# GpSimd column sums and roots, a single load queue, and a longer warm-up of TensorE in an attention layer with residual and norm

## The edit

- GpSimd, which did nothing, gets a stream of its own: three `partition_all_reduce` sums (q.bk, the bias row, the row sums) and the four inverse roots as a power of -0.5. TensorE's sums over ones (2 + 2 matmuls of 512 columns and 4 of one column) are gone, and so are ScalarE's roots and VectorE's Newton steps. Epsilon enters as a third tuple of the batch statistics. VectorE picks each row's own sum out of the reduced row with the identity.
- The first part of Wq is loaded by SyncE's queue behind the first part of x, no longer by ScalarE's. VectorE rounds all four parts of Wq, before it was one.
- The splits of Wk and of Q are interleaved on ScalarE and VectorE.
- The warm-up is two matmuls on a constant tile, then ten on a tile of changing numbers that a scan on VectorE makes.
- The output parts come in another order, and the last quarter is scaled and stored in two halves, by two queues.

```diff
-WARM_UP = 10
-R_AT = (2, 2)
+WARM_FLAT, WARM_UP = 2, 10
...
-OUT_PARTS = [(0, WHOLE, 7), (1, WHOLE, 1), (3, HALVES[0], 6), (2, WHOLE, 5), (3, HALVES[1], 0)]
+OUT_PARTS = [(0, WHOLE, 7), (1, WHOLE, 1), (2, WHOLE, 6), (3, HALVES[0], 5), (3, HALVES[1], 0)]
...
             sp.dma_start(xt_s[:, 0], xw[0][:, 0:ROWS]).then_inc(xt0_in, 16)
+            sp.dma_start(wq_s[:, 0], xw[0][:, ROWS:]).then_inc(wq0_in, 16)
...
-            pe.wait_ge(ones_done, 1)
+            ones = nc.const_aps.tensor(1.0, [P, P], F32)
+            for _ in range(WARM_FLAT):
+                pe.matmul(bank[:, 0, 0:P], ones, ones, start=True, stop=True)
+            pe.wait_ge(noise_set, 2)
             for _ in range(WARM_UP):
-                pe.matmul(bank[:, 0, 0:P], ones[:], ones[:], start=True, stop=True)
+                pe.matmul(bank[:, 0, 0:P], noise[:], noise[:], start=True, stop=True)
...
-            pe.wait_ge(summed, len(VALUE_UNITS) - 1)
-            for g in range(G):
-                mm = pe.matmul(bank[:, SUM_BANK, g:g + 1], sums[:, 0, cols(g)], ones[:, 0:1], start=True, stop=True,
-                               skip_group_check=True)
-            mm.then_inc(row_sums, 1)
...
-            act.dma_start(wq_s[:, 0], xw[0][:, ROWS:]).then_inc(wq0_in, 16)
...
-                act.activation(wq_h[:, c], wq_s[:, c], ACT.Copy).then_inc(wq_hi, 1)
...
+            round_wk(0)
+            round_wk(1)
+            act.wait_ge(bias_in, 16)
+            round_q(0)
+            round_wk(2)
+            round_q(1)
+            round_wk(3)
+            round_q(2)
+            round_q(3)
...
-            act.wait_ge(q_bk_done, C)
-            act.activation(q_bk_h[:], q_bk[:, C - 1], ACT.Copy).then_inc(q_bk_hi, 1)
-            act.wait_ge(r_mm, 1)
-            act.activation(r_rows[:], bank[:, 7], ACT.Copy).then_inc(r_done, 1)
             seed(0)
...
+            act.wait_ge(scaled, 2)
+            act.dma_start(out_t[:, G - 1, HALVES[1]], y[:, G - 1, HALVES[1]]).then_inc(last_stored, 16)
...
+        @block.gpsimd
+        def _(pool):
+            pool.wait_ge(wq_lo, C - 1)
+            pool.memset(minus_half[:], -0.5).then_inc(half_set, 1)
+            pool.wait_ge(q_bk_done, C)
+            pool.partition_all_reduce(r_rows[:], q_bk[:, C - 1], P, ADD_PARTITIONS).then_inc(r_done, 1)
+            pool.wait_ge(vb_part, C + 1)
+            pool.partition_all_reduce(vb_rows[:], vb[:], P, ADD_PARTITIONS).then_inc(vb_spread, 1)
+            pool.wait_ge(summed, len(VALUE_UNITS) - 1)
+            pool.partition_all_reduce(row_sum, sums[:, 0], P, ADD_PARTITIONS).then_inc(row_sums, 1)
+            pool.wait_ge(half_set, 1)
+            for g in range(G):
+                one = slice(g, g + 1)
+                pool.wait_ge(var_ready, g + 1)
+                pool.tensor_tensor(rs[:, one], mean_var[:, g, 1:2], minus_half[:, one], ALU.pow).then_inc(root_done, 1)
+                if g < G - 1:
+                    pool.wait_ge(root_done, g + 1)
+                    pool.tensor_scalar(shift[:, one], mean_var[:, g, 0:1], rs[:, one], -1.0, ALU.mult,
+                                       ALU.mult).then_inc(shift_ready, 1)
...
+            dve.memset(ratio[:], -0.97).then_inc(noise_set, 1)
+            dve.wait_ge(noise_set, 1)
+            dve.tensor_tensor_scan(noise[:], ratio[:], ratio[:], 0.37, ALU.mult, ALU.add).then_inc(noise_set, 1)
...
+                dve.wait_ge(*((wq0_in, 16) if c == 0 else (xw_in[c - 1], 16)))
+                dve.tensor_copy(wq_h[:, c], wq_s[:, c]).then_inc(wq_hi, 1)
...
+            dve.wait_ge(row_sums, 1)
+            row_sum_g = row_sum.rearrange("p (g k) -> p g k", k=P)
+            dve.tensor_tensor(row_sum_g, row_sum_g, ident[:].unsqueeze(1).broadcast_to([P, G, P]),
+                              ALU.mult).then_inc(own_sums, 1)
+            dve.wait_ge(own_sums, 1)
+            dve.tensor_reduce(rinv[:], row_sum_g, AX.X, ALU.add).then_inc(own_sums, 1)
+            dve.wait_ge(own_sums, 2)
+            dve.reciprocal(rinv[:], rinv[:]).then_inc(rinv_done, 1)
...
+            dve.wait_ge(root_done, G)
+            for half in HALVES:
+                dve.tensor_scalar(y[:, G - 1, half], y[:, G - 1, half], mean_var[:, G - 1, 0:1], rs[:, G - 1:G],
+                                  ALU.subtract, ALU.mult).then_inc(scaled, 1)
```

More of the change, by code:

```diff
@@ L21 @@
 F32R = mybir.dt.float32r
+ADD_PARTITIONS = bass.bass_isa.ReduceOp.add
 CORES = 8
@@ L64 @@
 O_BANKS = (0, 2, 3, 4)
-BIAS_BANK, SUM_BANK = 5, 6
 WHOLE, HALVES = slice(0, D), (slice(0, D // 2), slice(D // 2, D))
-OUT_PARTS = [(0, WHOLE, 7), (1, WHOLE, 1), (3, HALVES[0], 6), (2, WHOLE, 5), (3, HALVES[1], 0)]
-STAT_SLOTS = (0, 1, 3, 2, 4)
+OUT_PARTS = [(0, WHOLE, 7), (1, WHOLE, 1), (2, WHOLE, 6), (3, HALVES[0], 5), (3, HALVES[1], 0)]
+STATS, EPS_TUPLE = 6, 3
+STAT_WIDTH = 2 * STATS + EPS_TUPLE
+EPS_AT = (STATS, STATS, STATS, 2 * STATS)
 WVM_SPLITS = {3: 1, 12: 2, 13: 3}
-BM_UNIT, ROW_HI_UNIT, ROW_LO_UNIT, X_UNIT = 3, 4, 5, 8
-ROW_SPREAD_TILE = 11
+BM_UNIT, X_UNIT = 3, 8
 def gnn_attention(nc, xw, x, adj, Wk, Wv, WmT, keyT, value, biases, bm, ident_in, out):
@@ L94, in gnn_attention @@
         ident = sb("ident", [P])
-        ones = sb("ones", [P])
-        ones_r = sb("ones_r", [P], F32R)
+        ratio, noise = sb("ratio", [P]), sb("noise", [P])
         bias_c = sb("bias_c", [3, C])
@@ L101, in gnn_attention @@
         rinv = sb("rinv", [G])
[L102 to L106, removed]
+        stats, mean_var = sb("stats", [G, STAT_WIDTH]), sb("mean_var", [G, 2])
+        minus_half, rs, shift = (sb(n, [G]) for n in ("minus_half", "rs", "shift"))
         raw = [sb(f"raw{k}", [PIECES, W]) for k in range(SLOTS)]
@@ L140, in gnn_attention @@
         wm_l = sb("wm_l", [C, D], F32R)
-        vb = sb("vb", [D])
-        vb_h, vb_l = sb("vb_h", [D], F32R), sb("vb_l", [D], F32R)
+        vb, vb_rows = sb("vb", [D]), sb("vb_rows", [D])
+        row_sum = sums[:, 1]
         t_s = sb("t_s", [KT, ROWS])
@@ L177, in gnn_attention @@
         summed, row_sums, rinv_done = sem("summed"), sem("row_sums"), sem("rinv_done")
+        own_sums = sem("own_sums")
         o_done, o_hi, o_lo = sem("o_done"), sem("o_hi"), sem("o_lo")
         projected, y_done, stats_done = sem("projected"), sem("y_done"), sem("stats_done")
-        var_ready, dev_done = sem("var_ready"), sem("dev_done")
-        root_op = [sem(f"root_op{g}") for g in range(G)]
-        shift_ready = sem("shift_ready")
+        var_ready, half_set, eps_set = sem("var_ready"), sem("half_set"), sem("eps_set")
+        root_done, shift_ready = sem("root_done"), sem("shift_ready")
         scaled, normed = sem("scaled"), sem("normed")
@@ L246, in _ @@
                 load_block(item)
-            for g in range(G):
-                sp.wait_ge(*((scaled, 1) if g == G - 1 else (normed, g + 1)))
+            for g in range(G - 1):
+                sp.wait_ge(normed, g + 1)
                 sp.dma_start(out_t[:, g], y[:, g]).then_inc(out_stored, 16)
+            sp.wait_ge(scaled, 1)
+            sp.dma_start(out_t[:, G - 1, HALVES[0]], y[:, G - 1, HALVES[0]]).then_inc(out_stored, 16)
             sp.wait_ge(out_stored, 16 * G)
+            sp.wait_ge(last_stored, 16)
         @block.tensor
@@ L297, in _ @@
                 for d in range(C):
[L298 to L304, removed]
                     mm = times(bank[:, d], (wk_h[:, o, cols(d)], wk_l[:, o, cols(d)]),
@@ L354, in _ @@
                 v_h, v_l = parts(V0 + j)
[L355 to L363, removed]
                 if kt in VALUE_FIRST:
@@ L430, in _, with round_wk, round_q @@
                 act.activation(xt_h[:, c], xt_s[:, c], ACT.Copy).then_inc(xt_hi, 1)
-                act.activation(wq_h[:, c], wq_s[:, c], ACT.Copy).then_inc(wq_hi, 1)
-            for o in range(C):
+            def round_wk(o):
                 act.wait_ge(wk_in[o], 16)
                 act.activation(wk_h[:, o], wk_s[:, o], ACT.Copy).then_inc(wk_hi, 1)
-            act.wait_ge(bias_in, 16)
-            for o in range(C):
+            def round_q(o):
                 act.wait_ge(q_done, o + 1)
                 act.activation(q_h[:, o], bank[:, 4 + o], ACT.Identity, bias=bias_c[:, 0, o:o + 1]).then_inc(q_hi, 1)
+            round_wk(0)
[7 more added lines that the diff above has]
+            round_q(3)
             for item in range(WM):
@@ L499, in _ @@
                     split_wvm(WVM_SPLITS[w])
[L500 to L505, removed]
             for d in range(C):
@@ L534, in split_pieces @@
                 minus_hi(lo_part[:, two], raw[k][:, two], hi_part[:, two]).then_inc(piece_lo, 1)
[L536 to L540, removed]
             for c in range(C):
+                dve.wait_ge(*((wq0_in, 16) if c == 0 else (xw_in[c - 1], 16)))
+                dve.tensor_copy(wq_h[:, c], wq_s[:, c]).then_inc(wq_hi, 1)
                 dve.wait_ge(xt_hi, c + 1)
                 minus_hi(xt_l[:, c], xt_s[:, c], xt_h[:, c]).then_inc(xt_lo, 1)
-                dve.wait_ge(*((wq0_hi, 1) if c == 0 else (wq_hi, c)))
```

(85 more changed lines are left out.)

31 lines of the change are left out of this document (7 added, 24 removed).

## The computation

```python
def _layernorm(x, axis=-1, eps=1e-05):
    m = jnp.mean(x, axis=axis, keepdims=True)
    v = jnp.var(x, axis=axis, keepdims=True)
    return (x - m) / jnp.sqrt(v + eps)
...
        q = query @ Wq.T + bq
        k = key @ Wk.T + bk
        v = value @ Wv.T + bv
        scale = q.shape[0] ** 0.5
        scores = jnp.einsum('nd,md->nm', q, k) / scale
        adj_scores = scores * adj_matrix
        adj_scores = jnp.where(jnp.abs(adj_scores) < 1e-05, -1000000000.0, adj_scores)
        prob = jax.nn.softmax(adj_scores, axis=-1)
        x = jnp.einsum('nm,md->nd', prob, v)
        return x @ Wm.T + bm
    x = _layernorm(x + _L0_gnn_ref(x, ...), axis=-1)
```

## Where the time went without the edit

| | before |
|---|---|
| time, median of 3 | 237.48 us |
| time of the profiled execution | 238.88 us |
| span of the profiled (slowest) core, core 2 | 237.1 us |
| spans of cores 0 to 7 | 234.6, 234.5, 237.1, 233.7, 234.1, 235.6, 234.0, 235.9 us |
| TensorE matmul busy | 228.4 us (96%), 1012 instructions |
| VectorE busy | 191.3 us (81%) |
| ScalarE busy | 123.3 us (52%) |
| GpSimd busy | 0.2 us |
| chain of waits, by engine | PE 94%, DMA 3%, DVE 2% |
| first Q matmul starts, cores 0, 3, 5, 7 | 6.97, 4.91, 7.27, 7.69 us |

### One profiled run, no edit

The page is one execution under the profiler, slowest core; times in us unless marked ns, Lnnn a source line. Parts: engine busy times, 40 slices in busy tenths (PEclk is TensorE's granted clock), DMA queues, the critical chain, the costliest instruction groups (busy, mean ns, idle before and its releaser), DMA issues.

```text
span 237.1 us, 2583 instructions; the slowest of 8 cores (233.7 to 237.1 us)
## 1 busy us (share of the span) xinstructions
PE 228.4 (96%) x1012; PEld 189.7 (80%) x1012; DVE 191.3 (81%) x223; ACT 123.3 (52%) x143; POOL 0.2 (0%) x4
## 2 busy tenths in 40 slices
PE   7799999999999999999999999999999999999990
PEld 7588888888888888888888888888888888888880
DVE  0775886979179999988898999987999999752584
ACT  2656686853145775663332955554555565343132
POOL 0000000000000000000000000000000000000000
PEclk9999999999999999999999999999999999999998
DMA  6999955000999885582401842404040000000022
GB/s 135 304 349 294 336 189 177 0 3 4 319 304 323 310 324 192 176 273 86 175 0 4 295 147 88 174 2 180 3 176 0 0 3 0 0 1 0 3 85 92
DMA packets 10286, 32.75 MB, mean 138 GB/s; under 512 B 801, under 2 KB 929, under 8 KB 8226
## 3 DMA queue, kind: packets, MB, share of 16 engines
q1 hardware_dynamic: 10130, 32.32, 40.4%
q10 hardware_dynamic: 144, 0.26, 0.3%
HBM read 31.53 MB, written 1.05 MB: 137 GB/s over the span
## 4 chain that ended last, share of the span: by engine, by line
PE 94%; DMA 3%; DVE 2%; ACT 0%; issue 0%
PE bank L258 29%; PE bank L260 29%; PE bank L259 29%; DMA xw_s<-xw_in 3%; PE bank L276 2%; PE bank L280 1%; PE bank L284 1%; DVE y L717 1%; DVE stats L723 0%; PE bank L382 0%; ACT xt_h L427 0%; DVE y L790 0%; PE bank L344 0%; PE bank L338 0%; DVE nt L743 0%
## 5 line engine op out<-in xcount | busy, mean ns | idle before, releaser
L260 PE MATMUL bank<-p_h,lo 128*128 128x512 f32 x128 | 49.9, 390 | 0.0
L258 PE MATMUL bank<-p_h,hi 128*128 128x512 f32 x128 | 49.9, 389 | 0.0
L258 PE MATMUL bank<-qp_h,hi 128*128 128x512 f32 x128 | 49.8, 389 | 0.0
L260 PE MATMUL bank<-qp_h,lo 128*128 128x512 f32 x128 | 49.8, 389 | 0.0
L259 PE MATMUL bank<-p_l,hi 128*128 128x512 f32 x128 | 49.8, 389 | 0.0
L259 PE MATMUL bank<-qp_l,hi 128*128 128x512 f32 x128 | 49.8, 389 | 0.0
L527 DVE TENSOR_TENSOR lo<-raw,hi 128x1024 fp32r<-128x1024 f32 x34 | 41.2, 1217 | 0.1
L409 ACT ACTIVATE hi<-raw 128x1024 fp32r<-128x1024 f32 x34 | 35.2, 1045 | 5.2 <-DMA raw<-keyT_in 5.2
L463 ACT ACTIVATE mag<-t_s 128x1024 f32<-128x1024 f32 (+1 forms) x17 | 17.2, 1012 | 34.1 <-DVE t_s L585 34.1
L479 ACT ACTIVATE p_h<-t_s 128x1024 fp32r<-128x1024 f32 (+1 forms) x17 | 17.2, 1010 | 32.8 <-PE bank L260 32.8
L585 DVE TENSOR_TENSOR t_s<-bank,adj_s 128x1024 f32<-128x1024 f32 (+1 forms) x17 | 19.7, 1158 | 10.8 <-DMA adj_s<-adj_in 6.6
(11 more groups left out here) (107 smaller groups left out, 241.0 us busy)
## 6 DMA issues: line engine op xcount, KB each, us to landing
raw<-keyT_in SPq DMA_DIRECT2D x8, 1024.0 KB, 11.4
adj_s<-adj_in SPq DMA_DIRECT2D x8, 1024.0 KB, 8.7
raw<-value_in SPq DMA_DIRECT2D x8, 1024.0 KB, 5.4
xw_s<-xw_in SPq DMA_DIRECT2D x3, 512.0 KB, 8.1
wk_s<-Wk_in SPq DMA_DIRECT2D x4, 256.0 KB, 9.7
raw<-WmT_in SPq DMA_DIRECT2D x1, 1024.0 KB, 18.1
raw<-Wv_in SPq DMA_DIRECT2D x1, 1024.0 KB, 7.3
y<-x_in SPq DMA_DIRECT2D x1, 1024.0 KB, 6.5
```

Of the source, the lines that this page charges most:

```text
L258: pe.matmul(dst, ah, bh, start=start, stop=False, skip_group_check=True)
L260: return pe.matmul(dst, al, bh, start=False, stop=stop, skip_group_check=True)
```

## Timing with the edit

The kernel now needs 1.2% less time.

The changed kernel takes 234.64 us (median of 4 runs, 234.55 to 234.70) against 237.38 us before (median of 4, 237.06 to 237.75). The ratio is 0.9879, 95% interval 0.9862 to 0.9897: 2.7 us less. Runs in which a whole die ran slower are left out of every comparison here.

A forecast was written before the change was run, and what follows sets the result against it. TensorE was taken to bound the kernel, running without a gap from first Q matmul to last matmul, with only the tail following. 237.5 - 1.9 - 0.6 - 1.2 + 0.4 = 234.2 us, range 232.5 to 237.3 us.

The forecast's parts named there:

- TensorE's sums over ones: On TensorE's path: eight short instructions of 0.95 us and four matmuls of 512 columns go, together 1.9 us less.
- The tail: After the residual add: without the Newton steps and with halves stored as they finish, 0.6 us less.
- The clock: At the first Q matmuls: earlier, longer warming with changing numbers has the clock up more often, 1.2 us less.
- Loading by one queue and rounding Wq on VectorE: Ahead of the first matmul: counted as nothing, since the bytes ahead of it stay the same.
- GpSimd's sums: Before the first score matmul and before the output projection: first and last sums both nearly fit, costing 0.4 us in all.
- the budget: From q_bk's end at 26.1 us to the first score matmul, less other work: the first sum may take 3.9 us unpunished.

## Looking back

### Why the prediction was right, and where it missed

Direction and size held: 234.2 us was forecast, with a range of 232.5 to 237.3 us, and 234.64 us was measured. That the sum came so near is in part luck, since its terms missed in both directions. Ahead of the first score matmul the terms came to a gain of about 1.4 us, and the slowest core gained about 0.8 us (its span fell from 235.7 to 232.8 us in the median, of which 2.1 us lie behind that matmul); behind it they came to 1.8 us, and every core gained about 2.1 us.

**The main cause.** It is the stretch from the first score matmul to the end. Behind the first score matmul a core takes 202.1 to 202.6 us instead of 204.4 us (204.35 to 204.5), with the full change as with the end of the change alone: about 2.1 us of the 2.7 us, on every core. About 1.4 us of that is TensorE's time that went (0.95 us for the eight short instructions against ones, 0.45 us for two matmuls of 512 columns), which agrees with the 1.37 us by which the stretch up to the last residual add shrank. The other 0.7 us (0.9 us on the slowest core) is the tail. A run bears this out. With all of the new start undone and only the end of the change kept (GpSimd summing the bias row and the row sums and taking the roots, the new order of the last rows, two half stores), the median of all core spans fell from 234.3 to 232.25 us, and the kernel took 234.89 us, 0.9874 of before, interval 0.9842 to 0.9907. The full change measured 0.9879, interval 0.9862 to 0.9897, with a median core of 232.4 us.

**TensorE's sums over ones, forecast 1.9 us.** The times of the instructions were right, but 0.45 us of them (the sum of q.bk) never reached the end: they stood where TensorE now waits for others. The term that arrived is 1.4 us.

**The tail, forecast 0.6 us.** It measured 0.88 us on the slowest cores (5.73 to 4.85 us from the residual add to the end) and 0.7 us between the medians of the eight cores (5.8 to 5.0 us), and mostly for a reason that the forecast did not have. The roots on GpSimd and the halves together save 0.15 us up to the last scaling (2.75 to 2.60 us): the power takes 0.55 us plus the way there and back, and two scalings of half a row group cost 0.73 us where one of a whole one took 0.55 us. The store gives the rest, 0.73 us on the slowest cores and 0.6 us between the medians. Before, two stores of 256 KB were issued back to back at the very end; now the first of them has gone ahead, and two pieces of 128 KB are left on two queues. This is read from the traces; no run took the stores or the order of the rows apart.

**The clock, forecast 1.2 us.** The single queue and the warm-up, put into the kernel before together, gave a ratio of 0.9961 (0.9942 to 0.9980), about 0.9 us, and nothing on a typical core (234.5 against 234.3 us). Alone, the queue gave 0.9987 (0.9969 to 1.0005) and the warm-up 0.9983 (0.9961 to 1.0006). The 0.9 us is uncertain: the three kernels took 237.09, 237.01 and 236.79 us, and the one with both has the best ratio only because the kernel before, run beside it, took 237.73 us, and 237.46 us beside the other two. What gain there is lies in the slowest of eight. A core with a mean granted clock of 0.989 or less stood in 21 of 31 runs before, and in 4 of 9 or 4 of 10 with the queue, with the warm-up or with both.

The step that failed is the mechanism of this term. The forecast had one way to a low clock, a warm-up too short. The traces show two. In the profiled executions of the eight kernels, six cores stood idle for 2.0 to 2.8 us before a Q chunk, and on these six alone the granted clock fell. On core 7 of the kernel before, idle for 2.8 us, it was 1.00 up to 7.0 us, 0.50 from 7.7 to 10.5 us and 1.00 again from 11.5 us, and four matmuls took 2.04 us instead of 1.07 us. (The record has nothing of the first rise; it gives 1.00 during the warm-up too.) It fell with the old and with the new warm-up; it did not fall on the cores that were idle for 1.9 us or less.

On thirteen other cores the record shows no fall, but the warm-up itself ran at the low pace to its end (4.5 to 4.6 us for its twenty matmuls, 3.3 us where the clock rose early), and so did the first Q matmuls (1.26 to 2.05 us for four, where 1.16 us is usual). Twelve of them came to Q with a wait of 0.4 us at most; the thirteenth, core 2 of the kernel before, had waited 1.84 us, and why it ran low stays open. Of this second kind there were 8 on 24 cores with the old warm-up and 5 on 40 with the new one, where four took 1.6 us at most, so the warm-up seems to help there, though so few cores do not show it.

In the profiled execution of the changed kernel there was neither: the longest wait before a Q chunk was 1.3 us, and no granted clock fell. The Trainium skill, page "TensorE: Matmul & The Clock Gate", Part 1, says that the default state is throttled and activity releases the throttle, with 1.2 GHz idle and 2.4 GHz busy; the granted clock of 0.50 and the two durations of four matmuls agree with these two levels.

**Loading by one queue and rounding Wq on VectorE, counted as nothing.** This step failed as an argument: the bytes ahead of the first matmul are the same, but the operands land earlier. With two queues in the kernel before, four of eight cores began Q at 6.97 to 7.69 us; with one, all began by 6.37 us. That was not worth time by itself, since the second chunk came no earlier and a wait of up to 2.2 us moved behind the first chunk. There the other half of the step, VectorE's rounding, shows. Where ScalarE rounds x and Wq one behind the other, the matmul comes 1.3 us after the start of the first rounding; with Wq on VectorE it is 0.7 us. That shortens such a wait by 0.6 us, and may be what keeps it shorter than the waits of 2.0 us and more in which the clock fell; it was not run by itself. With two queues put back into the changed kernel, two of five runs took 236.36 and 236.98 us and the others 234.54 to 234.90 us. But four runs with two queues, the old warm-up and ScalarE's rounding, with only the end of the change kept, had no such outlier either, so the queue's share is not shown.

**GpSimd's sums, forecast to cost 0.4 us for both.** The last one fits: 3.23 us, no wait of TensorE. The first does not: 4.11 us, and TensorE idles 1.5 to 1.6 us on every core. The step that failed is the budget, the 3.9 us that the first sum could take without holding TensorE up. It was read from the slowest core of the old order, where q.bk was ready 4.75 us after TensorE had begun the product with Wk. In the new order, with the splits of Wk and Q interleaved on ScalarE and VectorE, two splits of Wk stand between those of Q; it is 5.92 to 5.96 us on every core (4.74 to 4.92 us on every core of the kernels with the old order), so 1.2 us of the budget was gone before the sum began. A sum of 4.11 us against the 2.7 us that were left gives 1.4 us, and the way to GpSimd another 0.14 us. Moving the sum back does not cure it: with that sum on TensorE the kernel took 235.29 us (0.9913, 0.9882 to 0.9943), and a wait of 0.6 to 1.8 us for the rounded q.bk stood in the place of the other.

Ahead of the first score matmul the chain of splits and q.bk sets the time on every core of the changed kernel, and it held TensorE up on five of eight cores of the kernel before. So the full change and the end of the change alone reach that matmul at the same time, 29.6 to 30.6 us and 29.5 to 30.7 us. The 0.9 us of the start and the 3.0 us of the end alone (1.26%) would be 3.9 us, and 2.9 us (1.21%) was measured. Much of that difference need not be an overlap of causes. The end alone gave 2.1 us on the median core; the rest of its 3.0 us goes with four runs in which no core was at the low clock, and that is the kind of gain that the start is credited with. The intervals, 0.8 us either way for the end and 0.45 us for the start, would allow the difference too.

**What stays open.** The end alone had four runs, none with a core at the low clock, though its start is the one that gave 21 of 31 before. With 10 runs in 31 free of it, four such runs in a row would come about once in 90 times by chance (an estimate from these counts), so chance is a weak reason, and no other was found. Its time is somewhat flattered by it; the median core, 234.3 to 232.25 us, does not depend on it. Whether changing numbers in the warm-up matter, apart from its earlier start and two more matmuls, was not tried. Interleaving the splits was not run by itself: its price of 1.2 us is read from the traces, and what it saves was not measured apart (splits of Q held TensorE up to 1.8 us on four cores before, and on none after).

### What to carry to other kernels

When the time is that of the slowest of several cores, read the records of all of them: a change can be worth nothing on the typical core and still cut the time, or help each core and be hidden by an outlier. Work that moves from the bounding engine to an idle one is worth its time only where the bounding engine truly sets the pace; here such removals paid 1.4 us in one stretch and nothing in another, where a chain of other engines was longer. Work out what the moved work will run beside, too. Work out the budget for the moved work in the new order of instructions, not in the old one.

### What the runs showed of the hardware

GpSimd's sum and VectorE hold each other up. Timeline of core 3 of the changed kernel, around the first sum (start us, duration us, engine, line, operation):

```profile
23.83 1.22 DVE L521 TENSOR_TENSOR lo<-raw,hi 128x1024 fp32r<-128x1024 f32 x1
24.05 4.11 POOL L499 PARTITION_ALL_REDUCE r_rows<-q_bk  x1 [11.24 <-DVE q_bk L567]
24.96 3.27 DVE L521 TENSOR_TENSOR lo<-raw,hi 128x1024 fp32r<-128x1024 f32 x1
```

The split with both inputs in SBUF takes 1.22 us when alone. The one that began under the sum took 3.27 us and ended at 28.23 us, just behind the sum's end at 28.16 us. The sum took 4.11 us here and 4.13 us for the bias row, but 3.23 us for the row sums, when VectorE stood idle. The first split ran for 1.0 us beside the sum's start, about the 0.9 us by which that sum was longer. Around the second sum (143.05 to 147.18 us) the same core shows who is held up:

```profile
144.01 1.20 DVE L654 TENSOR_TENSOR t_s<-t_s,bank 128x1024 f32<-128x1024 f32 x1
145.15 2.12 DVE L671 TENSOR_TENSOR sums<-sums,t_s 128x1024 f32<-128x1024 f32 x1
```

The first has one input in PSUM and ran at its usual pace, the second has both in SBUF and ended with the sum (2.12 us, where it takes 1.22 us alone). By the Trainium skill, page "SBUF — State Buffer", section "SBUF: two separate sides", VectorE with two SBUF inputs and GpSimd reading SBUF contend for one exclusive port pair, and whichever starts first holds it for its whole instruction. The records agree that they contend, with 3.27 us in place of 1.22 us on one side and 4.11 us in place of 3.23 us on the other. They differ on how long GpSimd holds the pair: the two VectorE instructions ended 0.07 and 0.09 us behind the sums, though each takes 1.2 us alone, so they ran beside the last part of a sum that by the page would have kept them out to its end. (ScalarE's seed, which waits for the first sum, started 0.03 us behind it, so the recorded end is good.)

VectorE's loss did not reach the end, since ScalarE's seed waited for the sum and not for the split. GpSimd's did: the first sum stands in the chain that ends at the first score matmul. Had it taken 3.23 us, TensorE would have idled about 0.7 us there instead of 1.6 us; that is an estimate from the two durations, and no run kept VectorE's split away from the sum.

The sum over partitions is cheap. The Trainium skill, page "GPSIMD Engine Reference", section "Cross-partition — where GPSIMD wins", has 247,699 ns for a `tensor_reduce` along partitions at [128, 2048]; a quarter of that, some 62 us for [128, 512], is an estimate from that page. The `partition_all_reduce` of this kernel is another instruction, and measured 3.23 to 4.13 us for 128x512; for this instruction the measurement decides.
